# Four banks for the maxima and the jobs, three for the scores, in an attention and feed-forward layer

## The diff under test

`sc` becomes a ring of three single banks: the heads of even and of odd position (`par`) of a unit lie in separate banks, half units 2u and 2u + 1 modulo 3. The exponential is one instruction per half, two per unit. PE waits for the first half of unit 2p before it issues the scores of unit 2p + 1, and for the first half of 2p + 1 before those of 2p + 2; the second half is waited for before the weighted sum of the odd unit. The ring of fills and jobs gets four banks. ACT does the jobs of period p after the exponential of unit 2p + 1, where it was 2p + 2, and copies a finished chunk one unit after it, where it was two. In the feed-forward part one of the four gate and up banks comes from the ring. The fill, job and weighted matmuls are as before.

```diff
--- before.py
+++ after.py
@@ -193,7 +193,8 @@
         return jobs
 
     NO_BANK = ("R", "S", "FN", "W")
-    NRING = 3
+    NRING = 4
+    NSC = 3
     NPROBS = 4
 
     def turns(uses):
@@ -294,14 +295,17 @@
         parts_dram = nc.dram_tensor("parts_scratch", (2, 4, P, S), F16, kind="Internal").ap()
         x2_dram = nc.dram_tensor("x2_scratch", (B * S, D), F32, kind="Internal").ap()
 
-        sc = ctx.enter_context(nc.psum_tensor("sc", [P, 2, GH, QC], F32))
-        mx = ctx.enter_context(nc.psum_tensor("mx", [P, 2, BANK], F32))
+        sc = ctx.enter_context(nc.psum_tensor("sc", [P, NSC, HP, QC], F32))
+        mx = ctx.enter_context(nc.psum_tensor("mx", [P, NRING, BANK], F32))
         ov = ctx.enter_context(nc.psum_tensor("ov", [P, BANK], F32))
-        ms = ctx.enter_context(nc.psum_tensor("ms", [P, BANK], F32))
-        scf = sc[:].rearrange("p a h q -> p (a h q)")
-
-        PROLOGUE = [ms[:, :]] + [scf[:, BANK * i:BANK * (i + 1)] for i in range(3)]
-        RING = [ms[:, :], mx[:, 0, :], mx[:, 1, :]]
+        scf = sc[:].rearrange("p a h q -> p a (h q)")
+
+        RING = [mx[:, i, :] for i in range(NRING)]
+        PROLOGUE = RING
+
+        def sc_bank(u, par):
+
+            return sc[:, (2 * u + par) % NSC, :, :]
 
         class Banks:
 
@@ -392,10 +396,10 @@
         bias_row = attn[0:3, 0:4, :].rearrange("p a d -> p (a d)")
         bias_rest = attn[0:3, 4:8, :].rearrange("p a d -> p (a d)")
         bias_cut = parts[0:3, :, :, :].rearrange("p i a s -> p (i a s)").bitcast(BF16)[:, 0:3 * 4 * D].rearrange("p (i c) -> p i c", i=3)
-        GB = [scf[:, 0:BANK], scf[:, BANK:2 * BANK]]
-        UB = [scf[:, 2 * BANK:3 * BANK], scf[:, 3 * BANK:4 * BANK]]
-        YB = [mx[:, 0, :], mx[:, 1, :]]
-        TB = [ov[:, :], ms[:, :]]
+        GB = [scf[:, 0, :], scf[:, 1, :]]
+        UB = [scf[:, 2, :], RING[3]]
+        YB = [RING[1], RING[2]]
+        TB = [ov[:, :], RING[0]]
 
         block = ctx.enter_context(nc.Block())
 
@@ -722,15 +726,14 @@
                     n(av_done)
                     act.wait_ge(sc_ready, n(sc_ready))
                     w = width(l)
-                    nc.scalar.activation(probs[:, u % NPROBS, :, 0:w], sc[:, u % 2, :, 0:w], ACT.Exp,
-                                         scale=escale[:, 0:1]).then_inc(exp_done, 1)
-                    if u % 2 == 0:
-                        for job in jobs[u // 2 - 1] if u else []:
+                    for par in (1, 0) if u == NG * NU - 1 else (0, 1):
+                        nc.scalar.activation(probs[:, u % NPROBS, par * HP:(par + 1) * HP, 0:w], sc_bank(u, par)[:, :, 0:w],
+                                             ACT.Exp, scale=escale[:, 0:1]).then_inc(exp_done, 1)
+                    if u % 2 == 1:
+                        for job in jobs[u // 2]:
                             job_part(job)
-                    elif u > 2 and (l - 2) % NU in CHUNK_END:
-                        out_chunk(u - 2)
-                for job in jobs[NP - 1]:
-                    job_part(job)
+                    elif u and (l - 1) % NU in CHUNK_END:
+                        out_chunk(u - 1)
                 out_chunk(NG * NU - 1)
                 for job in [] if nxt else TAIL:
                     job_part(job)
@@ -1183,12 +1186,12 @@
                     for i, table in enumerate((later_a, later_b)):
                         for par in range(2):
                             rows = slice(HALF * par, HALF * (par + 1))
-                            nc.tensor.matmul(sc[:, u % 2, par * HP:(par + 1) * HP, 0:HALF * (i + 1)], key_rows[rows, i, :],
+                            nc.tensor.matmul(sc_bank(u, par)[:, :, 0:HALF * (i + 1)], key_rows[rows, i, :],
                                              table[rows, :, :], start=i == 0, stop=False, skip_group_check=True)
                 for hh in range(HP):
                     for par in range(2):
                         rows = slice(HALF * par, HALF * par + SROWS)
-                        last = nc.tensor.matmul(sc[:, u % 2, par * HP + hh, 0:w], ks[g][rows, hh, kt * P:(kt + 1) * P],
+                        last = nc.tensor.matmul(sc_bank(u, par)[:, hh, 0:w], ks[g][rows, hh, kt * P:(kt + 1) * P],
                                                 qs[g][rows, hh, q0:q0 + w], start=not is_diag(l), stop=True,
                                                 skip_group_check=is_diag(l))
                 last.then_inc(sc_ready, 1)
@@ -1238,7 +1241,6 @@
                 fill(1, f)
                 if f == 2:
                     scores(0, 0, 0)
-                    scores(0, 1, 1)
             evacuated("V", EARLY_V - 1)
             n.settle()
 
@@ -1302,9 +1304,9 @@
 
                 def ahead(u):
 
-                    pe.wait_ge(exp_done, n(exp_done))
-                    if u + 2 < total or nxt:
-                        scores((u + 2) // NU % NG, (u + 2) % NU, u + 2)
+                    pe.wait_ge(exp_done, n(exp_done, 1 + u % 2))
+                    if u + 1 < total or nxt:
+                        scores((u + 1) // NU % NG, (u + 1) % NU, (u + 1) % total)
 
                 def fills(u):
 
@@ -1316,6 +1318,8 @@
 
                 def weighted(u):
 
+                    if u % 2 == 1:
+                        pe.wait_ge(exp_done, n(exp_done))
                     g, l = divmod(u, NU)
                     qc, kt = UNITS[l]
                     w = width(l)
@@ -1327,7 +1331,7 @@
                         last = nc.tensor.matmul(ov[32 * h:32 * (h + 1), QC - w:QC],
                                                 vaug[:, kt, g * GH + h, :], probs[:, u % NPROBS, h % 2 * HP + h // 2, 0:w],
                                                 start=kt == 0, stop=kt == 2 * qc + 1)
-                        if h == 0 and l == NU - 3:
+                        if h == 0 and l == NU - 2:
                             last.then_inc(stack_free, 1)
                     last.then_inc(av_done, 1)
```

## The program it belongs to

```python
x = x + attn(layernorm(x))       # q, k = rmsnorm; softmax(q k^T / 4 + causal) v; then w_out, b_out
x = x + ffn(layernorm(x))        # w = lut[idx]; (silu(x gate^T) * (x up^T)) down^T

scores = jnp.einsum('bhqd,bhkd->bhqk', q, k) * scale
scores = jnp.where(causal[None, None], scores, min_val)
probs = jax.nn.softmax(scores, axis=-1)
out = jnp.einsum('bhqk,bhkd->bhqd', probs, v)
```

## Where the time went without the edit

| | us |
|---|---|
| median of three runs | 980.01 (979.03 to 980.4) |
| profiled execution, its own time | 981.04 |
| its span in the trace | 979.2 |
| busy PE / DVE / ACT / POOL | 775.6 / 740.4 / 485.7 / 242.3 |
| chain that ended last | DVE 43%, PE 41%, ACT 7%, issue 5% |
| mean granted TensorE clock | 0.933 of full speed |

### One profiled run, no edit

How to read it: one execution, slowest core, us unless ns; L and a number is a source line. 1 busy time by engine, 2 the same in 40 slices (tenths; PEclk the granted TensorE clock), 3 DMA queues, 4 the chain that set the end, 5 groups by cost and what they waited for, 6 DMA issues and landing times.

```text
span 979.2 us, 20068 instructions
## 1 busy us (share of the span) xinstructions
PE 775.6 (79%) x7366; PEld 484.8 (50%) x7366; DVE 740.4 (76%) x2227; ACT 485.7 (50%) x750; POOL 242.3 (25%) x237
## 2 busy tenths in 40 slices
PE   0734678787887878785888877798779899999998
PEld 0520444343454434343444434454335687888887
DVE  8528787889978788994888799768883466667675
ACT  1450366666655666663575666467788112121111
POOL 6220043435424433542343434300000000000000
PEclk9965599999999999998898999989999799999999
DMA  5032200002230000324001012230001011111100
GB/s 184 22 102 60 77 2 24 22 23 89 75 110 12 23 23 29 90 69 111 12 2 44 24 55 82 70 79 2 2 14 46 31 45 43 43 43 43 42 25 21
DMA packets 52999, 46.89 MB, mean 48 GB/s; under 512 B 7494, under 2 KB 46249, under 8 KB 52908
## 3 DMA queue, kind: packets, MB, share of 16 engines
q1 hardware_dynamic: 51196, 43.57, 14.8%
q10 hardware_dynamic: 1712, 2.11, 0.6%
HBM read 28.61 MB, written 16.78 MB: 46 GB/s over the span
## 4 chain that ended last, share of the span: by engine, by line
DVE 43%; PE 41%; ACT 7%; issue 5%; PEld 1%; POOL 0%; ACTq 0%; DVEq 0%; DMA 0%; PEldq 0%; SPq 0%; POOLq 0%
DVE maxj L864 14%; PE sc L1375 10%; DVE mfull L868 10%; PE ov L1327 6%; PE mx L1164 4%; DVE picked L1046 4%; PE sc L1191 3%; PE mx L1393 3%; ACT probs L725 3%; PE ms L1139 2%; DVE parts L849 2%; PE mx L1139 2%; PE ms L1164 2%; DVE xnT L1079 1%; PE sc L1186 1%
## 5 line engine op out<-in xcount | busy, mean ns | idle before, releaser
L725 ACT ACTIVATE probs<-sc,escale 128x1024 f32<-128x1024 f32 x320 | 321.9, 1032 | 122.7 <-PE sc L1191 113.0
L589 POOL TENSOR_TENSOR wlook<-wlook,picked 128x484 f32 (+1 forms) x144 | 177.3, 1237 | 296.9 <-DVE picked L1046 296.5
L864 DVE CUSTOM_DVE_ANT_0 maxj<-mx,causal 128x128 bf16<-128x128 f32 (+3 forms) x344 | 152.7, 484 | 18.1 <-PE mx L1164 9.9
L1327 PE MATMUL ov<-probs,vaug 128*32 128x256 f32 (+1 forms) x2560 | 165.7, 378 | 0.0
L1164 PE MATMUL mx<-ks,qs 48*128 48x512 f16 (+3 forms) x518 | 120.1, 351 | 49.9 <-DVE mdiag L864 23.6
L868 DVE TENSOR_REDUCE mfull<-mx 128x1 f32<-128x512 f32 x174 | 115.2, 684 | 32.6 <-PE mx L1164 20.4
L1191 PE MATMUL sc<-qs,ks 50*128 50x256 f16 (+1 forms) x1280 | 121.9, 269 | 18.5 <-issue 9.9
L1327 PEld LDWEIGHTS ov<-probs,vaug 128*32 128x32 f32 x2560 | 68.7, 112 | 69.9 <-issue 40.6
L1164 PE MATMUL ms<-ks,qs 48*128 48x512 f16 (+3 forms) x250 | 78.3, 355 | 25.8 <-DVE mdiag L864 10.3
L864 DVE CUSTOM_DVE_ANT_0 maxj<-ms,causal 128x384 bf16<-128x384 f32 (+3 forms) x168 | 77.5, 489 | 25.2 <-PE mx L1164 20.8
L551 POOL TENSOR_TENSOR rstd<-var,minus_half 128x4 f32<-128x4 f32 (+1 forms) x12 | 16.4, 1370 | 319.0 <-DVE var L806 319.0
(11 more groups left out here) (208 smaller groups left out, 1440.6 us busy)
## 6 DMA issues: line engine op xcount, KB each, us to landing
parts_scratch<-parts SPq DMA_DIRECT2D x16, 512.0 KB, 3.2
qs<-parts_scratch SPq DMA_DIRECT2D x96, 64.0 KB, 2.3
ks<-parts_scratch SPq DMA_DIRECT2D x96, 64.0 KB, 2.3
xin<-in_L_attn_x_dram SPq DMA_DIRECT2D x4, 1024.0 KB, 7.2
xres<-in_L_attn_x_dram SPq DMA_DIRECT2D x32, 128.0 KB, 2.2
x_scratch<-x2t SPq DMA_DIRECT2D x32, 128.0 KB, 1.7
xin<-x_scratch SPq DMA_DIRECT2D x8, 512.0 KB, 3.9
out_dram<-x2t SPq DMA_DIRECT2D x32, 128.0 KB, 1.7
```

The lines of the kernel that those rows point to most:

```text
L589: nc.gpsimd.tensor_tensor(w, w, picked[:, step % 2, 0:LW], ALU.add).then_inc(picked_free, 1)
L725: nc.scalar.activation(probs[:, u % NPROBS, :, 0:w], sc[:, u % 2, :, 0:w], ACT.Exp, scale=escale[:, 0:1]).then_inc(exp_done, 1)
L864: last = nc.vector.tensor_tensor_reduce(out=maxj[:, k, col:col + w], in0=src, in1=causal[:, BANK - w:], scale=1.0, scalar=LEAST, op0=ALU.a ...
L1327: last = nc.tensor.matmul(ov[32 * h:32 * (h + 1), QC - w:QC], vaug[:, kt, g * GH + h, :], probs[:, u % NPROBS, h % 2 * HP + h // 2, 0:w], ...
```

## Forecast, written ahead of the run

The prediction took DVE as nearest to a limit in the attention part, with its idle time left to win. From 980 us it took 32 for the fourth bank and added 16 for PE waits: 964 us, range 942 to 986.

## On the chip

The kernel now needs 4.6% less time.

| | before | after |
|---|---|---|
| median of four runs, us | 979.52 (976.13 to 980.4) | 933.13 (929.29 to 938.86) |
| ratio, 95% interval | | 0.9537 (0.9473 to 0.9602) |
| span of the profiled execution, us | 979.2 | 934.5 |
| its mean granted clock | 0.933 | 0.942 |
| busy PE / DVE / ACT, us | 775.6 / 740.4 / 485.7 | 762.4 / 732.2 / 534.4 |

The account below looks back on a forecast made before the run.

Parts of the forecast that it names:

- DVE is nearest to a limit: Attention part, 200 to 360 us: DVE busy 139.42 of 160 us, against PE 129.42 and ACT 100.57.
- the feed-forward part does not change: Last 233 us, PE busy 218.50 us: order stays as it was, so it was given nothing.
- DVE's waits for fills would fall by 32 us: Attention part: a fourth bank lets a whole pair be filled while a pair is read; half of 64 us back.
- the 64 us: DVE's hand-over waits for fills over four batches, 680 us, scaled from 17.0 us in the 180 from 300 to 480.
- The charge of 16 us: Attention part: PE waits for exponentials with the short lead where ACT has a long job between, 0.1 us in 160 periods.
- The reason given: Ring of fills: a fill takes two of three banks, so TensorE can refill only one while DVE reads the pair.
- The price: Attention part: halved exponentials add 52 us of ACT busy time, mostly hidden; PE waits with the short lead cost 16 us.
- 52 us of added ACT time: ACT in attention: two halved exponentials cost about 164 ns more than one whole, 320 times; 13 us a batch, mostly hidden.
- The rival: Score matmuls: short lead binds every period, 0.3 us of PE wait in 160, 48 us; 996 us; chance of slower 0.21.
- ACT's earlier jobs: Attention part: ACT doing jobs earlier frees banks sooner; no size of its own, left inside the 32 us.

## Review

### Why the prediction was wrong in size, and what gained the time

**The main cause.** The fourth bank in the ring of fills and jobs is what makes the kernel faster. With everything else of the change kept and the ring cut back to three banks, the kernel took 989.1 us; with four, 933.1: the bank is worth 56 us by the medians, and 50 to 54 between runs at nearly the same granted clock. The rest of the change, which frees that bank, costs 10 us against the kernel before (979), and 56 - 10 is the measured 46.

**What held.** It was said that DVE is nearest to a limit in the attention part, that the feed-forward part does not change, and that DVE's waits for fills would fall by 32 us, half of 64. The feed-forward part took 211.1 and 211.3 us. DVE's idle time before the fills' reductions fell from 101.0 to 67.1 us, 33.9, and by 37.0 against the ring of three. The half came near, with some luck: the 64 us were drawn from one stretch of 180 us, and over the whole kernel these waits, less the two longest (11.9 and 10.0 us), were 79. On this the Trainium skill, Perfetto Trace Analysis, section Optimizing Tensor Performance, says that independent matmul groups should rotate through PSUM banks, so that the evacuation of one overlaps the matmuls of the next. Both kernels do so, and the trace agrees: one bank more in the rotation took 37.0 us off DVE's waits.

**The step that failed: 32 us of idle time taken for 32 us of the kernel's time.** The bank was given what it takes off DVE's waits for fills, and nothing else. It gave 56. Between the two traces, with the ring of three and with four banks, lie 54.3 us: 37.0 are DVE's idle time before fills; 7.5 are its other idle time; and 9.8 are busy time, 742.0 to 732.2 us for the same 2227 instructions, which overlap in the trace where they follow one another without a wait. These 17.3 us stood in the sum at nothing. The charge of 16 us for the rest of the change was a little high too, since it cost 10. The two errors, 24 and 6 us, make up nearly all of the 31 by which the forecast was high.

**The mechanism, half right.** The reason given was that a fill needs a pair of banks at once, so that three banks let PE refill only one while DVE reads. With the ring of three filled bank by bank, the second bank waited for only after the first is filled, the kernel took 972.7 us: 16 of the 56 us, and this although the two matmuls of a pair no longer ran together (0.68 us for 0.39). From the first fill to the first copy, where nothing but fills uses the ring, this edit gives the whole gain of the fourth bank (28.5 to 24.6 us; four banks 24.6). Among the jobs it gives a third (51.0 to 48.6; four banks 43.9). There the waits point to what was not in the prediction: jobs that stand behind fills. With the fourth bank PE's waits before jobs for a bank of fills fell from 42 to 8 us, and those before fills for a bank of fills only from 41.0 to 38.4; bank by bank it was the other way round, 39 and 9.1. That these waits are what made the other 40 us is likely and not shown, since a wait of PE need not cost its length: giving the jobs the fourth bank for themselves took 1108.1 us, since jobs then wait for each other, and tells nothing on it.

**The price, near in size, wrong in place.** It was put at 16 us, all for PE waiting for exponentials with the short lead, with 52 us of added ACT time mostly hidden. Measured, it is 10 us. The halving was not hidden: halved exponentials alone in the kernel before took 987.5 us, 8.7 more, with 49.0 us more of busy time. If it costs as much in the changed kernel, the three single score banks, the short lead and the earlier jobs together add 1.6 us, less than the runs can tell from nothing. The last stretch of attention, which has no fills for DVE, went from 44.2 to 48.8 us, and to 48.1 already with the ring of three, but only to 45.4 with the halving alone: most of that loss is not the halving's. The 52 us itself came near by luck: it was 598 ns twice less 1032, but 598 ns are those of another operation and 1032 a mean of two widths. Of the exponential a half takes 691 ns and a whole 1118, and it is the overlap of the two halves that keeps the difference small.

**The rival, right in its wait and wrong in its effect.** The strongest way to a slower kernel was 0.3 us of PE waiting for an exponential in each of 160 periods, 48 us. That wait came: PE stands 27.4 + 19.6 = 47.0 us before the two groups of score matmuls, 0.29 us a period, where the kernel before has 7.5 + 1.4. It did not show in the time: the ring of three, which has 43.1 us of it, took 1.6 us more than the kernel before with the exponentials halved. That is the net of the short lead, the score banks and the earlier jobs, which no run takes apart. The likely reason, not tested by itself, is that DVE has filled banks before it while PE waits, and the next period is set by DVE. A wait of an engine is a price only where it is the last of its stage.

**What was not seen: the parts hold each other.** ACT's earlier jobs were taken as a small gain. In the kernel before they made it 20 us slower (998.5 us); left out of the changed kernel they made it 101 us slower (1034.1 us), ACT then waiting 225.6 us for scores and not 66.7. Of the kernels measured, the one with scores two units ahead was faster with ACT's jobs late, and the one with the short lead with the jobs early.

### What to carry to other kernels

Where two engines hand work over through a ring and are 81 and 87% busy, a buffer more can give back more than the idle time that it removes before the work of the ring: here 37.0 us of such waits came with 54.3 us of span. Count the other waits of the busier engine too, and its own busy time once it works without pauses. Look at what each use of a shared ring waits for, since the jobs' waits for banks went here and not the fills'. Before spending a scarce bank, try the part that costs no memory: wait for each buffer where it is first written, not for a pair at once (16 us here, and that with the pair's matmuls no longer together). And when the lead of one engine over another is shortened, move what stands between them in the other's order in the same step, and price both together.

### What the runs showed of the hardware

Halving an ACT exponential over 1,024 columns costs 0.15 to 0.18 us. In the kernel before, with the two halves one behind the other, 320 more instructions took 49.0 us more of busy time, 153 ns each; in the changed kernel they took 56.9 us, 178 ns each. The timeline shows pairs of halves at 1.26 to 1.31 us where one whole was 1.11 to 1.13. The Trainium skill, Perfetto Trace Analysis, section Optimizing Scalar/DVE Operations, gives a per-instruction overhead of about 51 ns for ScalarE on PSUM and 93 on SBUF, and about twice that as profiled latency. The exponential reads PSUM and writes SBUF; the measured cost is above both overheads and, for SBUF, under the latency.

Two matmuls of 48 rows and 512 columns that write two banks, issued in turn, took 0.39 us together, and 0.68 when both banks were filled one after the other. Over the whole kernel 384 of that width had the same mean, 406 and 404 ns, and 79.7 and 111.7 us of busy time.

With four banks the runs spread further than before, 929.29 to 938.86 us against 976.13 to 980.4, and went with the granted TensorE clock: the span was 927.3 us at a mean of 0.954 of full speed and 936.8 at 0.939. At 0.939 the kernel before took 976.4 and 978.3 us and the changed one 938.9, so at that clock the change is worth 38 to 39 us; whether it also brings the higher clock of some runs is not shown.
